# Fewer loads ahead of the first tile, filter blocks later in ScalarE's order, and six scores passed on by a reduction

## The diff under test

Three edits. The loads of the shared expert's weights move from ahead of the first tile to behind the first three iterations of SyncE's program, one behind each, and the two stores of zeros move to behind the loop. ScalarE runs the filter blocks of the next tile after that tile's evacuations, its first high part and the squares of the layernorm, where before it ran them ahead of the evacuations. The copy of the six scores becomes a maximum over groups of one element.

```diff
--- before.py
+++ after.py
@@ -257,16 +257,6 @@
             sp.dma_start(slot_c[:], c_slot).then_inc(small_in, 16)
             sp.wait_ge(filters_out, 48)
             load_filter(0)
-            sp.wait_ge(dve_setup, 3)
-            sp.dma_start(xn_rows[T:T + CAP, :], zeros[:]).then_inc(pads_out, 16)
-            sp.dma_start(out[T:T + CAP, :], zeros[:, 0:L]).then_inc(pads_out, 16)
-            sp.dma_start(ring[:, 0, 0:n_up * L].rearrange("p (a l) -> p a l", a=n_up),
-                         sh_gate.rearrange("(a p) l -> p a l", p=P)).then_inc(sh_gu_in, 16)
-            sp.dma_start(ring[:, 1, 0:n_up * L].rearrange("p (a l) -> p a l", a=n_up),
-                         sh_up.rearrange("(a p) l -> p a l", p=P)).then_inc(sh_gu_in, 16)
-            sp.dma_start(ring[:, 2, 0:NC * SI].rearrange("p (a i) -> p a i", a=NC),
-                         sh_down.rearrange("(a p) i -> p a i", p=P)).then_inc(sh_down_in, 16)
-
             def store(h, s):
                 sp.wait_ge(x1_ready, h + 1)
                 sp.dma_start(rows(x1_rows, h), x1[:, s, :]).then_inc(x1_out[s], 16)
@@ -295,11 +285,20 @@
 
             load_tile(2, 0)
             iteration(0, 0)
+            sp.dma_start(ring[:, 0, 0:n_up * L].rearrange("p (a l) -> p a l", a=n_up),
+                         sh_gate.rearrange("(a p) l -> p a l", p=P)).then_inc(sh_gu_in, 16)
             iteration(1, 1)
+            sp.dma_start(ring[:, 1, 0:n_up * L].rearrange("p (a l) -> p a l", a=n_up),
+                         sh_up.rearrange("(a p) l -> p a l", p=P)).then_inc(sh_gu_in, 16)
             iteration(2, 0)
+            sp.dma_start(ring[:, 2, 0:NC * SI].rearrange("p (a i) -> p a i", a=NC),
+                         sh_down.rearrange("(a p) i -> p a i", p=P)).then_inc(sh_down_in, 16)
             with sp.Fori(0, 13) as i:
                 iteration(i * 2 + 3, 1)
                 iteration(i * 2 + 4, 0)
+            sp.wait_ge(dve_setup, 3)
+            sp.dma_start(xn_rows[T:T + CAP, :], zeros[:]).then_inc(pads_out, 16)
+            sp.dma_start(out[T:T + CAP, :], zeros[:, 0:L]).then_inc(pads_out, 16)
             for h in range(NT - 3, NT):
                 iteration(h, h % 2)
 
@@ -790,7 +789,6 @@
                 prev, nxt, nxt2 = not among(h, -1, 0), not among(h, NT - 1), not among(h, NT - 2, NT - 1)
                 if nxt:
                     skip_block(h + 1, 1 - s)
-                    filter_blocks(h + 1, 1 - s)
                 if not among(h, -1, 0, 1):
                     keep_scores(h - 2)
                 if nxt:
@@ -805,6 +803,7 @@
                 if nxt2:
                     squares1(h + 2, s)
                 if nxt:
+                    filter_blocks(h + 1, 1 - s)
                     kv_high_part(h + 1, 1 - s, 1)
                 if nxt2:
                     sqrt1(h + 2)
@@ -1144,7 +1143,7 @@
 
             def six_scores(h):
                 dve.wait_ge(s8_ready, h + 1)
-                dve.tensor_copy(s6[:, 0:K], s8[:, 0:K]).then_inc(s6_ready, 1)
+                dve.tensor_reduce(s6[:, 0:K], s8[:, 0:K].unsqueeze(2), AX.X, ALU.max).then_inc(s6_ready, 1)
 
             def experts_marked(h):
 
```

## What the kernel has to compute

```python
def _L0_xattn_ref(v, k, bias, x1, x2, num_heads):       # x1 = x2 = ctx, k: (32, 512)
    vr = v.reshape(B, H, num_heads, L)                  # H = 32, num_heads = 8
    x1r = x1.reshape(B, H, num_heads, L)
    x2r = x2.reshape(B, H, num_heads, L)
    kv = vr[:, :, :, None, :] * x2r[:, :, None, :, :]
    k_f = jnp.fft.rfft(k.astype(jnp.float32), n=fft_size)
    y = jnp.fft.irfft(jnp.fft.rfft(kv, n=fft_size) * k_f[None, :, None, None, :], n=fft_size)[..., :L]
    y = y + kv * skip
    return jnp.einsum('bhijl,bhil->bhjl', y, x1r).reshape(B, D, L)

def _moe(x, gate_w, gate_up_proj, down_proj, shared_gate_w, shared_up_w, shared_down_w):
    scores = jax.nn.softmax(xf @ gate_w.T, axis=-1)     # 4096 tokens, 64 experts
    topk_w, topk_idx = jax.lax.top_k(scores, 6)
    ...                                                 # each expert takes up to 128 tokens
    gu = jnp.einsum('ech,ehi->eci', gx, gate_up_proj)
    g, u = jnp.split(gu, 2, axis=-1)
    hid = jax.nn.silu(g) * u
    eo = jnp.einsum('eci,eih->ech', hid, down_proj) * buf_w[..., None]
    routed = ...                                        # eo added to the rows of its tokens
    shared = jax.nn.silu(xf @ shared_gate_w.T) * (xf @ shared_up_w.T) @ shared_down_w.T
    return (routed + shared).reshape(b, s, h)

x = x + _L0_xattn_ref(_layernorm(x), L0_xattn_k, fside_S2_0, ctx_2048, ctx_2048, 8)
x = x + _L0_ffn_ref(_layernorm(x), ...)
```

## Where the time went without the edit

| | before |
|---|---|
| time, median of 3 runs | 1266.35 us (1262.06 to 1271.97) |
| the profiled execution, its own time | 1266.02 us |
| its span | 1263.9 us |
| TensorE busy in the span | 1150.1 us (91%) |
| TensorE busy in 0 to 24 us | 4.07 us |
| TensorE busy in 40 to 640 us | 583.12 us of 600 |
| GpSimd busy in 40 to 640 us | 490.02 us of 600 |
| copies of six scores (L1147), 32 | 30.7 us, mean 961 ns; 153 to 2408 ns |
| ScalarE idle ahead of the filter blocks (L725), 40 to 640 us | 106.0 us behind the filter's DMA, 29 times |
| ScalarE idle ahead of xn (L758), 40 to 640 us | 36.5 us behind VectorE's L1095 |

### Its profile

How to read it: one execution, slowest core, us unless ns; L and a number is a source line. 1 busy time by engine, 2 the same in 40 slices (tenths; PEclk the granted TensorE clock), 3 DMA queues, 4 the chain that set the end, 5 groups by cost and what they waited for, 6 DMA issues and landing times.

```text
span 1263.9 us, 17889 instructions
## 1 busy us (share of the span) xinstructions
PE 1150.1 (91%) x5241; PEld 877.6 (69%) x5241; DVE 829.8 (66%) x1369; ACT 548.4 (43%) x1012; POOL 697.2 (55%) x404
## 2 busy tenths in 40 slices
PE   2999999999999999999879999999888989888884
PEld 1777777777777777777768889986555656555552
DVE  1677787778777777877679994645555555545543
ACT  5455555555556555654412222214334443334331
POOL 4988988888898889887030000012433544444342
PEclk8999999999999999999889999999999899889987
DMA  6224423432343244332376344456999999999995
GB/s 198 75 74 121 118 81 102 120 102 81 118 120 100 81 120 120 90 100 69 123 169 198 101 124 121 114 156 179 304 287 287 260 308 293 271 287 277 305 244 86
DMA packets 93402, 204.89 MB, mean 162 GB/s; under 512 B 15495, under 2 KB 24455, under 8 KB 93232
## 3 DMA queue, kind: packets, MB, share of 16 engines
q1 hardware_dynamic: 78256, 168.23, 45.0%
q0 software_dynamic: 15104, 36.16, 12.5%
HBM read 152.65 MB, written 52.22 MB: 162 GB/s over the span
## 4 chain that ended last, share of the span: by engine, by line
PE 57%; DMA 19%; issue 8%; DVE 8%; ACT 4%; POOL 2%; SPq 1%; POOLq 0%; DVEq 0%; ACTq 0%
PE Y L546 10%; PE Y L421 8%; PE Y L423 7%; PE Y L422 7%; DMA out_dram<-o,idx_b 6%; DMA out_dram<-w,idx_b 5%; PE Y L630 4%; DMA stage<-xn_rows,idx_i 4%; PE Y L425 3%; PE OT L564 3%; PE DX L564 3%; PE DX L404 2%; ACT xn L758 2%; PE DX L444 2%; DVE s L1147 2%
## 5 line engine op out<-in xcount | busy, mean ns | idle before, releaser
L970 POOL TENSOR_TENSOR ring<-vT,cT 128x1024 f32<-128x1024 f32 x128 | 249.2, 1957 | 73.5 <-ACT vT L738 38.7
L421 PE MATMUL Y<-split,toep 128*128 128x512 f32 x576 | 250.4, 435 | 10.2 <-POOL split L978 10.2
L1102 DVE TENSOR_TENSOR z<-Y,cT 128x1024 f32<-128x1024 f32 x128 | 156.1, 1220 | 125.1 <-PE Y L425 89.4
L978 POOL TENSOR_TENSOR split<-ring,split 128x1024 fp32r<-128x1024 f32 x96 | 230.0, 2396 | 0.0
L423 PE MATMUL Y<-split,toep 128*128 128x512 f32 x576 | 228.5, 397 | 0.0
L422 PE MATMUL Y<-split,toep 128*128 128x512 f32 x576 | 228.3, 396 | 0.0
L630 PE MATMUL Y<-ring,xT 128*128 128x384 f32 x512 | 203.4, 523 | 14.6 <-DMA ring<-in_L_ffn_down_proj_dram 14.6
L1014 POOL DMA_INDIRECT stage<-xn_rows,idx_i x64 | 68.8, 1075 | 222.7 <-issue 207.4
L546 PE MATMUL Y<-split 128*128 128x384 f32 x768 | 152.0, 347 | 4.2 <-DVE split L1161 4.2
L1107 DVE TENSOR_REDUCE o<-z 128x128 f32<-128x1024 f32 x128 | 154.4, 1206 | 1.1
L546 PEld LDWEIGHTS Y<-split 128*128 128x128 f32 x768 | 137.9, 194 | 7.5 <-DVE split L1161 3.0
(11 more groups left out here) (150 smaller groups left out, 1872.9 us busy)
## 6 DMA issues: line engine op xcount, KB each, us to landing
ring<-_L_ffn_gate_up_proj_dram SPq DMA_DIRECT2D x64, 768.0 KB
ring<-in_L_ffn_down_proj_dram SPq DMA_DIRECT2D x64, 384.0 KB
gr<-filters SPq DMA_DIRECT2D x32, 512.0 KB, 3.8
stage<-in_x_dram SPq DMA_DIRECT2D x32, 256.0 KB, 3.5
stage<-in_ctx_dram SPq DMA_DIRECT2D x32, 256.0 KB, 3.7
x_rows<-stage SPq DMA_DIRECT2D x32, 256.0 KB, 3.2
xn_rows<-xn SPq DMA_DIRECT2D x32, 256.0 KB, 3.3
xT_rows<-xT SPq DMA_DIRECT2D x32, 256.0 KB, 2.8
```

Of the source, the lines that this page charges most:

```text
L421: pe.matmul(y, high, kv[:, s, 0, a, n], start=(a == 0), stop=False)
L970: pool.tensor_tensor(to.rearrange("p (b j i) -> p b j i", i=NH, j=NH), a, d, ALU.mult).then_inc(kvp_ready, 1)
L978: pool.tensor_tensor(kv[:, s, 1, c, :], kvp[c], kv[:, s, 0, c, :].bitcast(F32), ALU.subtract).then_inc(kv_ready, 1)
L1102: dve.tensor_tensor(zz[c % 2].rearrange("p (b j i) -> p b j i", j=NH, i=NH), YY[c % 2][:, :].rearrange("p (b j i) -> p b j i", j=NH, i=NH) ...
```

## Expected

The prediction took TensorE to set the pace in the tile loop, about 18.3 us a tile. It summed 13.5 us from 30 tiles and 4.5 us from the start to an 18 us gain, forecasting 1248 us, range 1238 to 1258.

## Measured

Run time went down by 1.2%.

The changed kernel takes 1252.22 us (median of 4 runs, 1245.25 to 1259.09), the kernel before 1266.73 us in the runs beside it (4 runs, 1262.06 to 1271.97). The ratio is 0.9884, 95% interval 0.9851 to 0.9916, so it is faster by 0.8 to 1.5%. The profiled execution of the changed kernel took 1248.97 us, with a span of 1247.0 us where it was 1263.9 us, 16.9 us less.

The account below looks back on a forecast made before the run.

Parts of the forecast that it names:

- The tile, 0.45 us times 30 = 13.5 us: Tile loop: xn comes 1.0 us earlier, TensorE's transposes start near 317.7 instead of 318.17; about 0.45 us a tile, 13.5 us.
- its own stop: TensorE's one stop inside a tile, at the transposes of the normalized rows, waiting for ScalarE's xn; about 0.45 us a tile.
- A reduction of six columns takes about 0.15 us and does not wait for GpSimd: VectorE after the second convolution: the six-score step falls from 1.16 to about 0.15 us, whatever GpSimd does.
- The start, 4.5 us: Before the first tile: cT out by 13.1 instead of 17.5 us, so the first convolution starts about 4.5 us earlier.
- The loads of shared weights crowd the filter's load, and moving them helps: At the start: moved loads of shared weights no longer crowd the filter loads; no separate size given.
- Filter blocks ahead of the second high part cost nothing: ScalarE in the tile: 1.35 us of filter blocks before the second high part, whose low part has slack; counted as nothing.
- The sum as separate terms: Whole kernel: tile gain 13.5 us plus start gain 4.5 us, added to 18 us, giving 1248 us.
- only the start would be won: Case in which the reduction waits for GpSimd like the copy: only the start gains, about 1262 us; no own chance.
- the strongest way to slower: Tile loop: filter blocks not hidden, GpSimd's low parts slip, 0.9 us net a tile, 1289 us; slower overall 0.03.
- the 18 us: Whole kernel: predicted total gain, 13.5 us from the tiles plus 4.5 us from the start.

## Looking back

### Why the prediction was right

The forecast was 1248 us, range 1238 to 1258, with 0.72 on faster by over 1%; measured were 1252.22 us and 1.2% (0.8 to 1.5%). The main cause of the gain is the six-score step: as a reduction it took 0.15 us in every tile, as a copy it waited inside for GpSimd and took 1.08 us (median), up to 2.41. The copies of tiles 0 to 28 each ended within about 0.1 us of the end of an instruction of GpSimd, and what one took beyond 0.7 us made the tile longer. With the reduction alone put into the kernel before, a tile fell from 18.26 to 17.82 us and the time to 1256.04 us.

- **The tile, 0.45 us times 30 = 13.5 us.** Right, a little large. Measured were 0.44 us a tile on average over 28 tiles, 12.3 us ((584.21 - 72.86) - (567.69 - 68.59)). The next two tiles took 16.54 and 18.04 us before, 16.55 and 18.03 us after, so two of the 30 tiles gained nothing. The bound was read rightly: ScalarE's normalized rows (xn), for which TensorE's transposes had waited, came 1 us earlier, but TensorE could gain only its own stop, and in the changed kernel the chain of waits from 300 to 345 us is TensorE alone. One reading on the way is off: steps of 0.24 us for the two matmuls from 316.84 us give 317.3 us for the transposes, not 317.7; a like pair of matmuls held TensorE for 0.86 us (320.74 to 321.60), and that gives 317.70.
- **A reduction of six columns takes about 0.15 us and does not wait for GpSimd.** Right: the 32 took 140 to 159 ns, also where it started at 318.18 us, just behind the start of a 2.42 us instruction of GpSimd (318.11). The Trainium skill, page "SBUF — State Buffer", section "Who interferes with whom", has the same: a `copy` can take a two-port mode and with it a port pair shared with GpSimd, held for a whole instruction, and a `tensor_reduce` on trn2 cannot. The traces agree on who waits; that it is a port they do not show.
- **The start, 4.5 us.** Right: the first convolution started 4.44 us earlier, and the first six-score step 4.27 us (72.86 to 68.59). Some tenths of it may be chance: with the reduction alone, where nothing ahead of the first convolution was changed, it started at 23.38 us instead of 23.94, 3.9 us behind the changed kernel's 19.50.
- **The loads of shared weights crowd the filter's load, and moving them helps.** Right as far as one trace shows, but worth nothing at the start here. With the loads alone moved, the filter blocks started 1.2 us earlier (with the reduction alone, and the loads in place, 0.5 us earlier). With ScalarE's order alone changed, the first convolution started at 19.58 us against 19.50 with the loads moved too, since the filter's load is then no longer what ScalarE waits for.
- **Filter blocks ahead of the second high part cost nothing.** Right: in the changed kernel GpSimd goes from product to low part without idle time (318.11, 320.48, 322.39), and with the reduction a tile takes the same 17.8 us with or without the new order.
- **The sum as separate terms.** This step failed, though the sum came out. The prediction said that if the six-score step kept waiting for GpSimd, only the start would be won, about 1262 us. With the copy put back into the changed kernel it took 1296.62 us. ScalarE's new order lets GpSimd start its products 1.2 us earlier in the tile (at 314.27, 1.96 us behind TensorE's transposes at 312.31; in the kernel before at 327.02, 3.14 us behind those at 323.88), while the six-score step begins 5.87 us behind them in both kernels (318.18 and 329.75). So the copy fell just past the start of a low part and took 2.3 us instead of 1.1. The same miss put the strongest way to slower in the wrong place: it was sought in filter blocks that are not hidden and push GpSimd's low parts back (1289 us), while with ScalarE's order alone changed the kernel took 1293.79 us, by way of the copy. That the two numbers lie close is luck. It did not hurt the forecast, since the reduction does not wait.

The prediction's 1248 us lies 4 us below the median and 1 us off the profiled execution (1248.97 us). The trace's gain of 16.9 us and the medians' 14.5 us differ by less than runs of one kernel do (1245.25 to 1259.09 us), so of what the time lacks of the 18 us only the 1.2 us of the tile term can be told. The gain of the start is seen in the traces only: reduction alone (1256.04 us) and full change (1252.22 us) have overlapping intervals.

### What to carry to other kernels

A tiny copy on VectorE beside a busy GpSimd is not priced by its size: look at the spread of its durations (here 0.15 to 2.41 us for six columns), compare its ends with the ends of GpSimd's instructions, and try the same move as a reduction over groups of one. Count only what exceeds the room of its chain (0.7 us here). And do not add up edits that shift the phase of two engines: ScalarE's new order cost 27 us with the copy and nothing in the tile with the reduction.

### What the runs showed that was not expected

- A waiting copy is not always let in at the end of the GpSimd instruction that holds it up. With only the loads moved, one copy of 128x6, of 32 in the one execution traced, took 9.15 us: it was passed over at four seams between GpSimd's instructions that follow each other without a gap, and ended when GpSimd itself ran out of work. The Trainium skill, page "SBUF — State Buffer", section "Summary: rules for kernel authors", states that the second to issue is blocked until the first finishes; this copy stayed blocked past that, so the measurement decides.
- The wait locks in. With ScalarE's new order 29 of 32 copies took 2.2 to 2.4 us: the longer tile did not move the copy away from the low part. In the changed kernel with the copy put back, GpSimd's products started 1.99 us and the copy 5.92 us behind TensorE's transposes at 314.05 us, as 1.96 and 5.87 us with the reduction: both shift with the transposes.
- The start varies from one execution to the next. The kernel before and the kernel with the reduction alone do the same work up to the first six-score step, but the granted clock of TensorE from 24 to 40 us was 0.70 in the first and 0.89 in the second. In both it sat idle from 28 to about 31 us and then worked without a stop, at a granted clock of 0.50 (1.2 GHz, matmuls 0.43 us apart) from 33 to 35 us; 1.00 (2.4 GHz, 0.23 us apart) came at about 37.2 us in the first and 35.5 us in the second. Of the two, the kernel with the reduction reached its first six-score step 1.7 us sooner (71.14 against 72.86 us), 0.6 us of it already there at the first convolution.
